# GRU scan with logits on one core: DVE's gate instructions with one input in PSUM

**Profiler page.** How to read it: one execution, slowest core, us unless ns; L and a number is a source line. 1 busy time by engine, 2 the same in 40 slices (tenths; PEclk the granted TensorE clock), 3 DMA queues, 4 the chain that set the end, 5 groups by cost and what they waited for, 6 DMA issues and landing times.

```text
span 1255.4 us, 17436 instructions
## 1 busy us (share of the span) xinstructions
PE 1078.9 (86%) x6040; PEld 809.2 (64%) x6040; DVE 808.3 (64%) x1491; ACT 697.7 (56%) x1203; POOL 811.1 (65%) x812
## 2 busy tenths in 40 slices
PE   7956778777777777788889999999999999999997
PEld 6853444444444444444478888888887888988876
DVE  6634555555555555555578777778777777777654
ACT  3533334343434343344357777777777778888644
POOL 0007777777777777777777777777777776666100
PEclk9988999999999999999999999999999999999999
DMA  8975555555555555555578888888888889999799
GB/s 283 355 228 159 165 157 166 156 166 158 166 155 167 158 168 156 164 157 168 151 206 286 283 274 286 278 276 289 283 278 284 281 287 306 307 303 306 267 363 332
DMA packets 127494, 294.28 MB, mean 234 GB/s; under 512 B 18096, under 2 KB 33456, under 8 KB 127408
## 3 DMA queue, kind: packets, MB, share of 16 engines
q0 software_dynamic: 51200, 157.34, 43.3%
q1 hardware_dynamic: 76208, 135.84, 30.5%
HBM read 171.30 MB, written 121.81 MB: 233 GB/s over the span
## 4 chain that ended last, share of the span: by engine, by line
POOL 42%; PE 31%; issue 13%; DMA 10%; DVE 3%; ACT 1%; SPq 0%; DVEq 0%; POOLq 0%; ACTq 0%
POOL gathered L351 42%; DMA gathered<-gate_table,index 4%; PE x_ps L496 4%; PE x_ps L497 4%; PE x_ps L498 4%; DMA out_dram<-logits 3%; DMA gate_table<-gates 3%; PE r_ps L416 2%; PE r_ps L428 2%; PE z_ps L428 2%; PE c_ps L416 1%; PE z_ps L416 1%; PE c_ps L432 1%; PE c_ps L428 1%; PE c_ps L429 1%
## 5 line engine op out<-in xcount | busy, mean ns | idle before, releaser
L351 POOL DMA_INDIRECT gathered<-gate_table,index x800 | 809.2, 1011 | 357.5 <-issue 214.4
L601 ACT ACTIVATE gates<-r_ps,zr_bias 128x512 f32<-128x512 f32 (+1 forms) x250 | 151.1, 605 | 244.0 <-PE r_ps L423 191.5
L805 DVE SCALAR_TENSOR_TENSOR c_ps<-c_ps,bias_sb,gates 128x512 f32<-128x512 f32 (+1 forms) x250 | 162.3, 649 | 172.9 <-PE c_ps L423 128.3
L603 ACT ACTIVATE gates<-z_ps,zr_bias 128x512 f32<-128x512 f32 (+1 forms) x250 | 150.8, 603 | 188.3 <-PE z_ps L423 145.5
L416 PE MATMUL r_ps<-ident,gathered 128*128 128x128 f32 x800 | 111.5, 252 | 154.0 <-DMA gathered<-gate_table,index 153.5
L810 DVE TENSOR_TENSOR kept<-gates,state 128x512 f32<-128x512 f32 (+1 forms) x250 | 145.8, 583 | 118.1 <-ACT gates L603 118.1
L625 ACT ACTIVATE logits<-x_ps,nan_row 128x512 f32<-128x512 f32 (+1 forms) x300 | 197.3, 678 | 21.8 <-PE x_ps L498 20.9
L416 PEld LDWEIGHTS r_ps<-ident,gathered 128*128 128x128 f32 x800 | 84.5, 141 | 178.7 <-DMA gathered<-gate_table,index 153.2
L814 DVE SCALAR_TENSOR_TENSOR gates<-gates 128x512 f32<-128x512 f32 (+1 forms) x250 | 146.3, 585 | 57.8 <-ACT gates L607 56.7
L817 DVE TENSOR_TENSOR state<-kept,gates 128x512 f32<-128x512 f32 (+1 forms) x250 | 147.7, 591 | 26.4 <-DVE gates L814 0.5
L607 ACT ACTIVATE gates<-c_ps,bias_sb 128x512 f32<-128x512 f32 (+1 forms) x250 | 149.5, 598 | 16.2 <-PE c_ps L416 15.5
(11 more groups left out here) (100 smaller groups left out, 1570.9 us busy)
## 6 DMA issues: line engine op xcount, KB each, us to landing
out_dram<-logits SPq DMA_DIRECT2D x192, 512.0 KB, 4.3
gate_table<-gates SPq DMA_DIRECT2D x24, 768.0 KB, 4.2
gathered<-gate_table,index POOLq DMA_INDIRECT x800
emb_rows<-in_L_rec_emb_table_dram SPq DMA_DIRECT2D x48, 256.0 KB, 4.7
out_dram<-logits SPq DMA_DIRECT2D x8, 213.0 KB, 3.2
logits<-in_r_input_ids_dram SPq DMA_DIRECT2D x1, 400.0 KB, 6.0
logits<-in_r_input_mask_dram SPq DMA_DIRECT2D x1, 400.0 KB, 6.2
gate_table<-gates SPq DMA_DIRECT2D x2, 192.0 KB, 9.2
```

Source lines behind the costliest of these rows:

```text
L351: nc.gpsimd.indirect_dma_start(gathered[:, q, n, :].bitcast(F32), None, table, bass.IndirectOffsetOnAxis(ap=index[:, g, n:n + 1], axis=0)) ...
L601: nc.scalar.activation(r_sb[:, b, 0:width], r_ps[:, b, 0:width], ACT.Sigmoid, bias=zr_bias[:, 1:2]).then_inc(s_r, 1)
L603: nc.scalar.activation(z_sb[:, b, 0:width], z_ps[:, b, 0:width], ACT.Sigmoid, bias=zr_bias[:, 0:1]).then_inc(s_z, 1)
L805: nc.vector.scalar_tensor_tensor(out=c_bank, in0=c_bank, scalar=bias_sb[:, 1, 2:3], in1=r, op0=ALU.add, op1=ALU.mult).then_inc(s_scaled, 1)
```

**Timings so far.**

| | us |
|---|---|
| median of 3 runs | 1263.59 |
| the 3 runs | 1258.02, 1263.59, 1264.37 |
| the profiled execution's own time | 1257.24 |
| its span, first to last instruction | 1255.4 |
| busy: PE, PEld | 1078.9 (86%), 809.2 (64%) |
| busy: DVE, ACT, POOL | 808.3 (64%), 697.7 (56%), 811.1 (65%) |
| first gather starts | 93.0 |

**Task.**

```
x = emb_table[input_ids]                       # 2048 x 50 x 128
xp = x @ kernel + b_i                          # xz, xr, xh
per step:
    rec = h @ rec_kernel + b_r                 # rz, rr, rh
    z = sigmoid(xz + rz);  r = sigmoid(xr + rr)
    hh = tanh(xh + r * rh)
    h = z * h + (1 - z) * hh
logits = h_last @ emb_table.T                  # 2048 x 12501
```

**Modification.** The sigmoid of z is written over its own input in PSUM, and no longer into SBUF. The new part of the state is written into the `c_ps` bank of the block, and no longer over the candidate in SBUF. So L810 reads z from PSUM and the state from SBUF, L814 reads z from PSUM and the candidate from SBUF and writes PSUM, and L817 reads `kept` from SBUF and the new part from PSUM. Waits and order are as before, and so are the line numbers.

```diff
-        z_sb, r_sb, cand = gates[:, 0], gates[:, 1], gates[:, 2]
+        r_sb, cand = gates[:, 1], gates[:, 2]
...
-                nc.scalar.activation(z_sb[:, b, 0:width], z_ps[:, b, 0:width], ACT.Sigmoid, bias=zr_bias[:, 0:1]).then_inc(s_z, 1)
+                nc.scalar.activation(z_ps[:, b, 0:width], z_ps[:, b, 0:width], ACT.Sigmoid, bias=zr_bias[:, 0:1]).then_inc(s_z, 1)
...
-                z, r, new, kept_b, c_bank = (t[:, b, 0:width] for t in (z_sb, r_sb, cand, kept, c_ps))
+                z, r, new, kept_b, c_bank = (t[:, b, 0:width] for t in (z_ps, r_sb, cand, kept, c_ps))
...
                 dve.wait_ge(s_cand, g + 1)
-                nc.vector.scalar_tensor_tensor(out=new, in0=z, scalar=-1.0, in1=new, op0=ALU.add, op1=ALU.mult).then_inc(s_new, 1)
+                nc.vector.scalar_tensor_tensor(out=c_bank, in0=z, scalar=-1.0, in1=new, op0=ALU.add, op1=ALU.mult).then_inc(s_new, 1)
                 dve.wait_ge(s_kept, g + 1)
                 dve.wait_ge(s_new, g + 1)
-                nc.vector.tensor_tensor(h, kept_b, new, ALU.subtract).then_inc(s_state, 1)
+                nc.vector.tensor_tensor(h, kept_b, c_bank, ALU.subtract).then_inc(s_state, 1)
```

**Outcome.** Faster: a run takes 3.5% less time than it did.

The changed kernel takes 1216.3 us (median of 4 runs, 1213.4 to 1217.9) against 1260.8 us (4 runs, 1255.4 to 1264.4) for the kernel before: a ratio of 0.9648, 95% interval 0.9602 to 0.9694. The forecast was 1217 us. The profiled execution took 1213.4 us, 43.8 less than the 1257.2 of before.

A forecast was written before the change was run, and what follows sets the result against it. The prediction took POOL issuing gathers to bound the first phase and nearly-level POOL and PE the second. 28.8 + 12.8 = 41.6 us off 1257.2 gives 1215.6, plus 1.4 makes 1217 us; range 1207 to 1235.

The forecast's parts named there:

- first phase: First 25 steps, two full lanes, 16 gathers a step: 400 gathers each 72 ns shorter, 28.8 us less, the upper bound.
- second phase: Next 25 steps, 12 gathers a step: POOL's step falls to 15.33 us, a gain of 12.8 us, bounds 0 to 17.1.
- rival (a): Second phase: PE's floor is reached, gaining 17.1 us there; time 1211 us; chance 30%.
- the squares of the durations: Second phase: gathers fall at random, held in proportion to duration squared; L790 and L792 keep 35%, 0.31 us a step.
- PE's floor: Second phase: PE's own least time for a step, 15.16 us, seen in step 41 with PE busy throughout.
- rival (d): Gathers: not held by the inputs at all, or the new forms hold them the same way; no change, 1257 us; chance 4%.
- +65 ns for L814: L814 with PSUM input and output: 65 ns longer, by L805 against L814; bounds -10 to +65 ns.
- third phase: Steps from 50 on, where POOL waits for PE: no gain, first 12 steps unchanged at 145.3 us.
- (b): Second phase: L790 and L792 hold as much as all five instructions did before; time 1228 us; chance 11%.
- (c): L817, SBUF first and PSUM second input, still holds gathers in the first and second phase; time 1230 us; chance 7%.
- (e): Third phase: DVE's path becomes the bound through PSUM use by L814 and L817; slower, for example 1273 us; chance 3%.
- 1.4 us: Whole kernel: added to 1215.6 us because timed runs lie above the profiled execution, giving 1217.

The follow-up runs named there:

- e9: Changed kernel plus one unused DVE instruction a block in steps 1 to 23, z (PSUM) times r (SBUF), ahead of L810: 1217.1 us.
- e3: Changed kernel with the state's high part formed from kept (SBUF) and the new part (PSUM) instead of copied from the state: 1213.9 us.
- e4: Changed kernel plus one unused DVE instruction a block in steps 1 to 23, state times r (both SBUF), behind L810: 1215.6 us.
- e8: Changed kernel plus one unused DVE instruction a block in steps 1 to 23, state times r (both SBUF), ahead of L810: 1233.5 us.
- e5: Changed kernel plus one unused DVE instruction a block in steps 1 to 23, z (PSUM) times r (SBUF), behind L810: 1217.3 us.
- e6: Changed kernel plus one unused DVE copy of the state within SBUF a block in steps 1 to 23, behind L810: 1217.9 us.
- e2: Changed kernel with z's sigmoid back in SBUF, only the new part in PSUM, so L810 and L814 have two SBUF inputs: 1238.6 us.
- e1: Changed kernel with the new part back over the candidate in SBUF, only z in PSUM, so L817 has two SBUF inputs: 1221.1 us.

**Why the prediction was right.**

**What bounds.** POOL in the first phase: shown. The busy times of e9's first phase are

```profile
103.19:604.94 501.75, 397.49 (x1902) 227.62 (x1902) 346.86 (x527) 207.72 (x325) 379.29 (x403) 1.00 0.60 171
```

DVE has 52 us more work there than in the changed kernel (346.9 against 294.6) and the phase is as long; what changes the gathers' mean (945, 964, 993, 1001 and 1002 ns) changes the phase (501.9, 508.4, 517.4, 522.4 and 522.2 us). 400 gathers of 1.250 us are 500 us.

**The first phase, 28.8 us forecast.** Measured 27.5. The forecast's upper end was the right one: with no instruction left in that phase that has two SBUF inputs, no gather is held. The rest is that the phase is now 1.9 us longer than its 400 gathers, while before it was as long as they were.

**The second phase, 12.8 us forecast.** Measured 16.2, nearly the 17.1 of rival (a). The mis-sized term is the hold that stays with L790 and L792: forecast 0.31 us a step by the squares of the durations, measured (961 - 945) x 12 = 0.19 us. POOL's step is then 12 x (0.961 + 0.305) = 15.19 us, level with PE's floor of 15.16: PE's weight loads waited 2.0 us for gathers, against 16.4 in the earlier trace rows, and e3's shorter gathers (a step of 12 x (0.956 + 0.305) = 15.13 us) gained nothing more:

```profile
PEld r_ps L416 <- DMA gathered<-gate_table,index: 2.0, 4, 0.8
```

The squares assume that gathers fall at random on DVE's instructions. e4 against e8 shows that they do not. The trace of before shows it too: in its second phase L790 and L792 held 19 gathers, for 3.2 of the 23.1 us that all gathers took over 0.945 us each, 14% and not 35%. After the change they hold 45, for 4.4 us, because L790 now meets 36 gathers instead of 3. So the share by squares was too large for either trace, and by 3 us in a sum of 42. That L790 holds was an assumption on the pessimistic side, and it was true.

**What holds a gather.** The step held: two SBUF inputs do (58 of 58 beside L811 in e8), one in SBUF and one in PSUM does not (945 ns in e5 and e9). The Trainium skill's page SBUF — State Buffer (Who interferes with whom) states both: two SBUF inputs contend with a GpSimd instruction that reads SBUF, and at most one, outside the two-port modes, does not contend with GpSimd; these gathers agree. By the inference in the same section, that descriptor generation is not stalled by tensor_tensor, these gathers would not have been held at all: that was rival (d), and e8 measured 1233 where it would have had no loss against 1216. What the gather does at 0.13 us, read its offsets or something else, no run here shows, so the inference itself stays open; at the later of the gather's two places (last section) a two-input instruction does not lengthen it, which would fit. The copies L790 and e6's L812 have one SBUF input and hold too; why they do is not shown.

**Durations.** +65 ns for L814 was wrong: 5 to 8 ns. So PSUM as output is not what makes L805 longer than L814; L805 also has a scalar per partition, but no run took that away. L810 and L817 as forecast (689 and 688 ns). ACT writing PSUM was within its bounds: L603 took 662 ns, against 688 into SBUF before. None of it shows on a path. The 500 ns that the squares took for L790 are not its own length: see the last section. The 0.8 us of the third phase, which the forecast had unchanged, is not explained.

**Rivals.** (a) was nearer than the forecast in the second phase. (b) and (d) are out by the time. (c), L817 with PSUM second: out, 70 gathers beside it in e2 and none held. e1, in which L817 does hold, shows that (c) was priced too high: the profiled execution took 1223 us and not 1230. (e): the third phase did not get longer.

**The sum.** The gain was 2.2 us larger than forecast (43.8 for 41.6), mostly in the second phase. I added 1.4 us for how the timed runs lie above the profiled one; they lie 2.9 above it (1216.3 against 1213.4). The two errors nearly cancel, so that 1217 came within 1 us is partly luck. The rivals' times lack the 1.4: the profiled 1213.4 lies between the forecast's 1215.6 and (a)'s 1211.3, about as far from the one as from the other. That the spread of the timed runs came from where gathers fall is not shown; it halved, from 9.0 to 4.5 us.

**What to carry to other kernels.**

Where POOL issues indirect DMAs back to back, give DVE's two-input instructions one operand in PSUM, or keep them away from the gathers' starts: it is the operands' place that holds POOL, not DVE's load. Copies within SBUF count among those that hold. Look for it in the spread of one instruction's duration: 0.945 us alone and up to 1.47 beside certain instructions is a wait that no semaphore shows. And before a cost is spread evenly over a loop, see whether two engines run in step; if they do, the place of one instruction decides between nothing and 18 us.

**What the runs showed of the hardware.**

A gather has two places where DVE can hold it. Beside an instruction with two SBUF inputs it is held only if that instruction was already running at the gather's start, and then until it ends plus about 0.82 us. A copy within SBUF (0.42 us at 512 columns, one input) holds there too, and a second time near the gather's end: in e6 the copy L812 runs from 375.84 to 376.26 inside a gather of 1.04 us, which ends 0.11 us after it. In all 29 cases of e6 in which a copy began 0.44 to 0.52 us into a gather, the gather ended 0.12 us after the copy; the two-input instruction of e4 at the same place did not lengthen it (0.95 us in the timeline of e4 above).

```profile
375.84 0.42 DVE L812 COPY gates<-state 128x512 f32<-128x512 f32 x1
...
375.33 1.04 POOL L351 DMA_INDIRECT gathered<-gate_table,index  x1 [0.30 <-issue]
```

The gather also holds the copy. In the 10 cases of e6 in which the copy began 0.53 to 0.63 us into a gather, the copy took 0.57 to 0.66 us instead of 0.42 and ended 0.25 us after the gather. The 500 ns of L790 in the earlier trace rows are a mean of this kind: in the trace of before 28 of its 52 runs at 512 columns took 0.47 to 0.62 us, in the changed kernel 3 of 52. One of them in the trace of before:

```profile
772.14 0.56 DVE L790 CAST state_hi<-state 128x512 fp32r<-128x512 f32 x1
...
771.07 1.38 POOL L351 DMA_INDIRECT gathered<-gate_table,index  x1 [0.30 <-issue]
```
